# Attention in eight groups: which unit of the row maximum stands fourth in a slot

## The diff under test

The order in which a group's units are dealt out to the slots changes; the units themselves, their number and the cost used for filling a slot do not. While units of a step `j` are left, a slot takes for its first three a wide one (over 256 keys), for its fourth a narrow one (128 or 256 keys, which only the diagonal has), and for further ones wide ones again; among those that fit, it takes the other half of the rows (`par`) than the unit before. Where no unit of the wanted width is left in the step, one of the other width is taken. The wait for a group's q and k moves to the first unit in the new order.

```diff
 def place_units():
 
-    cost = [u[5] + 110 for u in UNITS]
+
     room = []
     for g in range(MAX_FROM, MAX_TO):
         j, b = [(j, b) for j in range(NJ) for b in range(T * j + T)][g % BLOCKS]
         room.append(1 + T - max(0, b - T * j))
-    slots, done, full, u = {}, 0, 0, 0
+    cost = [u[5] + 110 for u in UNITS]
+    left = [[u for u in range(len(UNITS)) if UNITS[u][0] == j] for j in range(NJ)]
+    slots, full, done, par = {}, 0, 0, 1
+
+    def fit(u, behind):
+        return (UNITS[u][5] <= CH // 2) != behind, UNITS[u][3] == par
+
     for g, r in zip(range(MAX_FROM, MAX_TO), room):
         full += r * sum(cost) / sum(room)
         slots[g] = []
-        while u < len(UNITS) and (done + cost[u] / 2 <= full):
+        while any(left):
+            rest = next(us for us in left if us)
+            u = min(rest, key=lambda u: fit(u, len(slots[g]) == T - 1))
+            if done + cost[u] / 2 > full:
+                break
+            rest.remove(u)
             slots[g].append(u)
-            done += cost[u]
-            u += 1
-    assert u == len(UNITS)
+            done, par = done + cost[u], UNITS[u][3]
+    assert not any(left)
     return slots
...
+FIRST_UNIT = {e[1]: e for _, e in reversed(ORDER) if e[0] == "unit"}
...
-            if e[2] == 0:
+            if e == FIRST_UNIT[n]:
                 pe.wait_ge(qk_in[n % 2], LOADS * (n // 2 + 1))
```

## What the kernel has to compute

```python
# B = 2, S = 2048, H = 16 heads of D = 16
scores = jnp.einsum('bhsd,bhtd->bhst', q, k) * scale
causal = jnp.triu(jnp.ones((S, S), dtype=bool), k=1)
scores = jnp.where(causal, -jnp.inf, scores)
probs = jax.nn.softmax(scores, axis=-1)
out = jnp.einsum('bhst,bhtd->bhsd', probs, v)
```

## The kernel as it stood

| | |
|---|---|
| time, median of 3 (lowest to highest) | 1440.22 us (1439.13 to 1443.64) |
| time of the profiled execution | 1440.45 us |
| its span | 1438.6 us |
| TensorE matmul busy | 1308.4 us (91%) |
| VectorE busy | 1147.5 us (80%) |
| ScalarE busy | 862.0 us (60%) |
| GpSimd busy | 227.7 us (16%) |
| chain that ended last | PE 70%, DVE 21%, ACT 4% |

### Its profile

How to read it: one execution, slowest core, us unless ns; L and a number is a source line. 1 busy time by engine, 2 the same in 40 slices (tenths; PEclk the granted TensorE clock), 3 DMA queues, 4 the chain that set the end, 5 groups by cost and what they waited for, 6 DMA issues and landing times.

```text
span 1438.6 us, 22187 instructions
## 1 busy us (share of the span) xinstructions
PE 1308.4 (91%) x8224; PEld 785.5 (55%) x8224; DVE 1147.5 (80%) x2638; ACT 862.0 (60%) x1157; POOL 227.7 (16%) x205
## 2 busy tenths in 40 slices
PE   5999999867899999999999999999999989999996
PEld 4888888744443434443443443433334335888886
DVE  6678888886698888888888888988978953677775
ACT  5655555401276676666666766766756777556554
POOL 4003333432200210110210200201101021001000
PEclk9999999966699999999999999999989989999998
DMA  3124444941480430620700800702601121244312
GB/s 127 39 92 140 140 149 127 215 164 44 101 120 9 64 65 10 93 36 9 113 17 9 128 9 9 120 9 31 97 9 36 49 79 56 76 126 137 96 45 73
DMA packets 88740, 110.30 MB, mean 77 GB/s; under 512 B 25308, under 2 KB 60892, under 8 KB 87004
## 3 DMA queue, kind: packets, MB, share of 16 engines
q1 hardware_dynamic: 88632, 108.88, 32.3%
HBM read 64.62 MB, written 42.21 MB: 74 GB/s over the span
## 4 chain that ended last, share of the span: by engine, by line
PE 70%; DVE 21%; ACT 4%; issue 3%; DMA 0%; DVEq 0%; POOL 0%; SPq 0%; ACTq 0%
PE m_ps L1081 20%; PE o_ps L1118 18%; DVE maxes L1018 10%; PE ups_a L610 5%; PE yps_c L627 5%; PE s_ps L1102 5%; PE yps_a L627 5%; PE ups_c L610 4%; PE gps_a L658 4%; DVE masked L1021 3%; DVE xmv_a L392 2%; PE gps_c L643 2%; PE tps_a L636 1%; ACT probs L997 1%; PE gps_a L643 1%
## 5 line engine op out<-in xcount | busy, mean ns | idle before, releaser
L997 ACT ACTIVATE probs<-s_ps 128x1024 f32<-128x1024 f32 (+3 forms) x640 | 541.8, 896 | 259.4 <-PE s_ps L1102 257.9
L1018 DVE TENSOR_REDUCE maxes<-m_ps 128x1 f32<-128x512 f32 x768 | 489.4, 684 | 69.5 <-PE m_ps L1081 67.4
L1081 PE MATMUL m_ps<-kT,qT 64*128 64x512 f32 (+3 forms) x1280 | 445.2, 455 | 58.7 <-DVE maxes L1018 40.2
L1081 PEld LDWEIGHTS m_ps<-kT,qT 64*128 64x128 f32 x1280 | 200.1, 191 | 411.5 <-DVE maxes L1018 279.6
L1102 PE MATMUL s_ps<-qT,kT 64*128 64x512 f32 (+3 forms) x1280 | 314.2, 400 | 7.0 <-ACT probs L997 6.8
L1118 PE MATMUL o_ps<-probs,v_w 128*32 128x512 f32 (+3 forms) x2560 | 309.8, 557 | 0.2 <-POOL probs L966 0.2
L1021 DVE CUSTOM_DVE_ANT_0 masked<-m_ps,mask 128x384 f32<-128x384 f32 (+3 forms) x512 | 233.6, 485 | 52.7 <-PE m_ps L1081 50.8
L966 POOL TENSOR_SCALAR_AFFINE_SELECT probs<-probs 128x512 f32<-128x512 f32 x128 | 82.2, 642 | 713.4 <-ACT probs L997 713.4
L1102 PEld LDWEIGHTS s_ps<-qT,kT 64*128 64x128 f32 x1280 | 170.2, 190 | 37.3 <-ACT probs L997 30.8
L1118 PEld LDWEIGHTS o_ps<-probs,v_w 128*32 128x32 f32 x2560 | 51.0, 109 | 72.6 <-issue 60.3
L506 DVE TENSOR_TENSOR h_lo_c<-hsq_c,h_hi_c 128x512 fp32r<-128x512 f32 x64 | 46.2, 723 | 55.6 <-ACT h_hi_c L343 28.8
(11 more groups left out here) (124 smaller groups left out, 1892.9 us busy)
## 6 DMA issues: line engine op xcount, KB each, us to landing
qT<-qkT_parts SPq DMA_DIRECT2D x96, 128.0 KB
kT<-qkT_parts SPq DMA_DIRECT2D x48, 256.0 KB
qkT_parts<-qk_hi_a SPq DMA_DIRECT2D x32, 256.0 KB, 4.7
qkT_parts<-qk_lo_a SPq DMA_DIRECT2D x32, 256.0 KB, 4.6
sumsT<-osum SPq DMA_DIRECT2D x32, 256.0 KB, 2.5
table_a<-in_rot SPq DMA_DIRECT2D x8, 768.0 KB, 7.4
xin_a<-in_x SPq DMA_DIRECT2D x8, 512.0 KB, 3.6
xres_a<-in_x SPq DMA_DIRECT2D x8, 512.0 KB, 5.3
```

Source lines behind the costliest of these rows:

```text
L997: act.activation(probs[:, b % PBUF, 2 * hp:2 * hp + 2, off:CH], s_ps[hp][:, :, off:CH], ACT.Exp, scale=D ** -0.5).then_inc(exp_done, 1)
L1018: dve.tensor_reduce(out, m_ps[:, i % MB, 0:width], AX.X, ALU.max).then_inc(max_read, 1)
L1081: pe.matmul(m_ps[:, i % MB, 0:width], qT[n % 2][r0:r0 + HR, j, hp, t * P:(t + 1) * P], kT[n % 2][r0:r0 + HR, hp, k * CH:k * CH + width], s ...
```

## Expected

The prediction took TensorE and VectorE together to bound the kernel where the change acts. 64 waits, each 0.48 us longer, make 31 us; counting on a third, 10 us, it predicted 1430 us, between 1412 and 1449 us.

## Measured

Run time went down by 2.4%.

The changed kernel takes 1402.92 us (median of 4, 1398.72 to 1408.33), against 1439.68 us (median of 4, 1437.12 to 1443.64): a ratio of 0.9756, 95% interval 0.9719 to 0.9793 (the two medians alone divide to 0.9745, which lies inside it).

A forecast was written before the change was run, and what follows sets the result against it.

The forecast's parts named there:

- What bounds the kernel: Where the change acts, TensorE and VectorE bound it together through three banks; each runs dry at some point of a slot.
- The mechanism: Three wide units ahead of the products with v give VectorE more work while TensorE is away; the narrow one fills soon.
- slots of wide units alone keep their wait: Wide slots late in a step keep their wait for TensorE, 0.20 us in a slot of wide units alone.
- The size: Shorter VectorE waits behind the products with v: 31 us in sum, of which a third, 10 us, was counted on.
- 64 long waits: VectorE's waits after half of 128 narrow pairs, each 0.68 - 0.20 = 0.48 us longer, 31 us together.
- That haircut: Only a third of 31 us counted, 10 us: slots become less even and late wide slots keep their wait.
- The other side: Four-wide slots hold up scores and exponentials, 0.1 us in half of 320 slots: 16 us, 1452 us; chance of slower 0.28.

## Looking back

### Why the kernel became faster, and why the forecast was too small

**The main cause.** VectorE reduces the units of the maximum, and it was starved when TensorE turned from the units to the products with v. These take TensorE 1.07 us; with the product of the next unit, which takes 0.5 us before it can be reduced, VectorE must live for that time on the units that the three banks hold. Three wide ones are about 1.9 us of work, on the first of which it has already begun, and nearly last: in slots of four wide units alone 0.20 us of waiting stay. With a 128-key unit among the three, 0.33 us of work are missing (0.28 us instead of 0.61 us), and the measured waits were 0.44 and 0.60 us. The change puts wide units ahead of the products and a narrow one behind them. With the same sets of units in the slots, the place of the narrow ones alone moved the time like this (groups at full clock; the third column counts the units of at most 256 keys that stand ahead of the products of their slot):

| narrow units stand | sets of units in the slots | narrow ones ahead of the products, of 32 | a group of 40 slots | VectorE busy in it | time, ratio to the old order |
|---|---|---|---|---|---|
| first in the slot | new | 31 | 103.85 us | 89.26 us | 1.0053 |
| third, just ahead of the products | new | 28 | 100.68 us | 88.85 us | 0.9899 |
| fourth, just behind them (the change) | new | 5 | 96.86 us | 89.08 us | 0.9756 |
| as they came (the kernel before) | old | 20 | 101.20 us | 89.71 us | 1 |
| fourth | old | 9 | 98.50 us | 89.46 us | 0.9877 |

VectorE's work is the same in all rows within 0.9 us; the rest of a row's length is its idle time. The place alone, in the old sets, gives 2.70 of the 4.34 us of a group, and the new sets give the other 1.64 us, but only in that place: in the same new sets with the narrow units first, a group is 2.65 us longer than in the old order. The ratios also hold the clock, which fell in five of the seven groups compared before and in none of those with the narrow units first or third; so the lengths of groups, and not the ratios, tell what the order is worth.

**What bounds the kernel: right as far as the runs show.** The forecast said that TensorE and VectorE bound the kernel together and that each runs dry at some point of a slot. TensorE's matmuls were busy for 96.06 of the 101.20 us of a group, and yet the group became 4.34 us shorter with the same matmuls, so that share did not tell of a limit. The gain came for the most part out of VectorE's idle time, 11.49 us a group before and 7.78 us after. The Trainium skill (Perfetto Trace Analysis, "Identifying the Most-Contended Engine") says that matmul busy time is a poor measure of headroom because matmuls are pipelined, and asks to look at the share of weight loads; by that rule there was room (40.48 of 101.20 us, 40%), and the trace agrees.

**The mechanism: right.** The forecast said that with three wide units ahead of the products VectorE holds more work while TensorE is away. In two slots of a group waits of 0.73 and 0.61 us became 0.05 us or less, and moving the narrow unit ahead of the products brought 0.60 us (first) and 0.44 us (third) back. It also said that slots of wide units alone keep their wait; they did, at 0.20 to 0.22 us of waiting and 2.70 us a slot before and after.

**The size: this step failed.** The forecast put the removable part of the waits at 31 us (64 long waits, each 0.48 us above the wait that remains) and then counted on a third of it, 10 us, because the slots would become less even: four wide units and a narrow one, then three and a narrow one. That haircut was wrong, and it is 21 of the 27 us between the forecast of 1430 us and the 1402.92 us measured; the rest fits the clock, told below, for which the forecast had no term. The idle time of VectorE behind the units' products fell by 34.3 us, from 118.2 to 83.9 us. The run with the narrow units fourth in the old sets tells against the haircut directly: the new sets, which the forecast counted as a loss, made a group another 1.64 us shorter.

That 34.3 us lie so near the 31 us is in part luck. In the trace before, 52 waits behind the units' products last 0.55 to 0.9 us, not 64, and 22 such are left after; they gave back 21 us. Waits of 0.3 to 0.55 us, which the forecast did not count, went from 45 to 25 and gave 7.5 us, and longer ones 5 us.

The longer slots did grow, and the shorter ones gave it back: from the products of slot 31 to those of slot 32 it is 2.83 us before and 3.23 us after, and from there to slot 33 2.69 and 2.14 us. A likely reason is that the ring of banks runs on across the border of a slot, so that VectorE sees only the sequence of widths; no run varied that alone. Lengths of stretches of one group at full clock, from the starts of the products with v in the trace:

| slots of a group | before | after |
|---|---|---|
| 4 to 11 | 19.92 us | 18.69 us |
| 12 to 19 (mostly wide units) | 20.44 us | 20.75 us |
| 20 to 23 (units of step 0) | 10.21 us | 9.45 us |
| 24 to 30 (steps 1 and 2) | 19.71 us | 17.98 us |
| 31 to 36 | 17.53 us | 16.28 us |
| 37 to 3 of the next group | 13.42 us | 13.66 us |

Where the alternation of longer and shorter slots stands (4 to 8, 31 to 36) the time fell, so the unevenness did not take the gain. The stretch from 12 to 19, which in the new order has one unit more, and the one from 37 to 3 lost 0.3 and 0.2 us.

**The other side: it did not come.** The strongest way to a slower kernel was a slot with four wide units that holds up the scores and exponentials for 0.1 us more in half of the slots, 16 us in all; its 1452 us lay outside the forecast's own range, which ended at 1449 us. The groups show no such cost that is not given back, as in slots 31 and 32 above; ScalarE's idle time behind the scores even fell, from 257.9 to 223.1 us.

**A smaller part: the clock.** In the profiled execution before, a group with a stretch at the low clock (mean 0.97) took 103.50 us against 101.20 us. In seven groups before there were four of that kind and the last one with more, in total 720.7 us against 7 x 101.2 = 708.4 us; after it was 682.4 us against 7 x 96.9 = 678.3 us. So some 8 us of the 38 us in these executions are fewer stretches at the low clock, and 30 us are shorter slots. It is not the cause of the order's worth: with the narrow units first, all seven groups ran at full clock, and it was the slowest kernel of all, 1444.7 us. Why the clock fell less often in the new order than in the old one stays open.

**What stays open.** How the 1.64 us that the sets bring divide between the pairs and the slots of six and eight units was not tried. A fourth bank for the units was not tried either. With the products with v cut to half, the two orders differ by 66 us (1427.32 against 1361.55 us), but the old order then ran at a mean clock of 0.85 to 0.93 in the three groups read, the new one at 0.98. Over 29 of a group's 40 slots, read where both ran at full clock, the order is worth 0.86 us with half of the products and 2.09 us with all of them, as the gap that the products leave would have it; the other 11 slots are not settled.

### What to carry to other kernels

Where one engine fills a short ring of buffers for another and leaves for a longer piece of other work, the reader lives on what the last few buffers hold: put the costliest items there, and a cheap one behind the gap. Sum the idle time of the reading engine over such gaps, less the wait that stays with the best order seen, and take a fraction of it only for a reason that a trace shows; moving the narrow item one place across the gap was worth 3.82 of 100.68 us of a group here. Judge by the reader's busy time and idle time, since its busy time stays constant while the producer's modelled busy share hides the room.

### What the runs showed of the hardware

- Less work for TensorE did not make the old order much faster: with the products with v cut to half, it gained 0.5% (ratio 0.995, 0.991 to 0.9989). Its granted clock in the groups read fell from 0.97 to 1.00 down to 0.85 to 0.93, in stretches at 0.50 as long as 24 us, while 17 slots at full clock went from 41.91 to 37.91 us, so the cut saved time and the clock took it back. The new order, with the same cut, kept 0.98 and gained 2.6% over itself uncut (0.9503 against 0.9756). In the 10 us ahead of the fall at 733 us the products took 0.64 us instead of 1.07 us in each slot, and VectorE was busy for 9.96 us. The Trainium skill (TensorE: Matmul & The Clock Gate, "What's actually happening") says that the clock follows how busy the array has been and that only two levels exist, 1.2 and 2.4 GHz; the 0.50 and 1.00 of these stretches agree with the two levels.
- A stretch at the low clock cost less than half its length in one group: the group of 103.50 us had a mean clock of 0.97, so by an estimate from that mean about 6 us at the low level (2 x 0.03 x 103.5 us), and took 2.3 us more than its like.
